# A mixture of experts in blocks of two tiles and of one, written out, in one block with its routing

## What was changed

The slots now come in 39 tiles of 128. They are cut into 15 blocks of two tiles and 9 of one, 24 blocks. Each expert takes one pair block for each full or nearly full 256 of its slots and at most one single block; single blocks stand at 0, 2, ..., 16, pair blocks at 1, 3, ..., 17 and 18 to 23. In a single block the first product is made in plain F32 from the loaded weights, with neither weights nor rows split; the second product is split as before. The slot numbers take more operations (`over`, `counts`, `late`, `shift`, `singles_at`), and the expert list has 39 entries made from 16 ends. The loops are gone: every engine's program is written out for the 24 blocks. GpSimd reads the tile numbers straight from `token_of` and `row_of`, without copies. Routing and experts are one block, with no barrier between them, and share PSUM banks.

```diff
-NB = (TOP * N + E * (BLK - 1)) // BLK
-ST = NB * BT
+ST = (TOP * N + E * (P - 1)) // P
+PAIR_BLOCKS = (ST - E) // BT
+SINGLE_BLOCKS = ST - BT * PAIR_BLOCKS
+BLOCKS = PAIR_BLOCKS + SINGLE_BLOCKS
...
+    pair = [b % 2 == 1 or b >= 2 * SINGLE_BLOCKS for b in range(BLOCKS)]
+    tiles = [BT if p else 1 for p in pair]
...
+                def hidden(b):
+
+                    u = b % 2
+                    if pair[b]:
+                        pe.wait_ge(rows_split, pairs_to[b] + 1)
+                    else:
+                        pe.wait_ge(rows_copied, b - pairs_to[b] + 1)
+                        pe.wait_ge(w1_in[u], 32 * (b // 2 + 1))
+                    for m in range(FT):
+                        part = slice(m * P, (m + 1) * P)
+                        if pair[b] and m % HC == 0:
+                            pe.wait_ge(w1_split, 2 * pairs_to[b] + m // HC + 1)
+                        if b and m % 2 == 0:
+                            pe.wait_ge(hid_full, (b - 1) * FT + m + 2)
+                        for c in range(KC):
+                            if pair[b]:
+                                ins = split_products(nc, ps_h[:, m, :], (w1_hi[:, c, part], w1_lo[:, c, part]),
+                                                     (rows_hi[:, u, c, :], rows_lo[:, u, c, :]), c == 0, c == KC - 1)
+                            else:
+                                ins = t.matmul(ps_h[:, m, 0:P], w1_sb[:, u, c, part], rows_full[:, c, :], start=(c == 0), stop=(c == KC - 1))
+                        if m % 2 == 1:
+                            ins.then_inc(hid_ps, 1)
...
+                turn(0)
+                for b in range(BLOCKS):
+                    hidden(b)
+                    if b + 1 < BLOCKS:
+                        turn(b + 1)
+                    outputs(b)
...
+                high_w2(0, 0)
+                turned_rows(0)
+                high_w1(1)
+                for b in range(BLOCKS):
+                    cols = tiles[b] * P
+                    for m in range(FT):
+                        if m % 2 == 0:
+                            act.wait_ge(hid_ps, b * QUADS + m // 2 + 1)
+                            if b:
+                                act.wait_ge(hid_split, (b - 1) * QUADS + m // 2 + 1)
+                        s.activation(hid[:, m, 0:cols], ps_h[:, m, 0:cols], ACT.Relu, bias=b1_sb[:, b % 2, m:m + 1]).then_inc(hid_full, 1)
+                        if m == 3:
+                            high_w2(b, 1)
+                    if b + 1 < BLOCKS:
+                        turned_rows(b + 1)
+                        if pair[b] and next_pair[b] is not None:
+                            high_w1(next_pair[b])
+                        high_w2(b + 1, 0)
...
+                low_w2(0, 0)
+                low_w1(1)
+                for b in range(BLOCKS):
+                    u, cols = b % 2, tiles[b] * P
+                    for q in range(QUADS):
+                        two = slice(2 * q, 2 * q + 2)
+                        dve.wait_ge(hid_full, b * FT + 2 * q + 2)
+                        if b and q == 0:
+                            dve.wait_ge(y_ps, b * 2)
+                        v.tensor_copy(hid_hi[:, two, 0:cols], hid[:, two, 0:cols]).then_inc(hid_high, 1)
+                        dve.wait_ge(hid_high, b * QUADS + q + 1)
+                        v.tensor_tensor(hid_lo[:, two, 0:cols], hid[:, two, 0:cols], hid_hi[:, two, 0:cols].bitcast(F32),
+                                        ALU.subtract).then_inc(hid_split, 1)
+                        if q == 1:
+                            low_w2(b, 1)
+                    if b + 1 < BLOCKS:
+                        if pair[b + 1]:
+                            low_rows(b + 1)
+                        if pair[b] and next_pair[b] is not None:
+                            low_w1(next_pair[b])
+                        low_w2(b + 1, 0)
...
+                    for s in range(tiles[b]):
+                        v.tensor_tensor(res[:, u, s, :], ps_y[:, s, 0:D], b2_sb[:, u, :], ALU.add).then_inc(y_sb, 1)
...
+                for b in range(BLOCKS):
+                    load_w1(b)
+                    if b < 2:
+                        load_b1(b)
+                        load_w2(b)
+                    else:
+                        load_w2(b)
+                        load_b1(b)
+                    if b:
+                        load_b2(b - 1)
```

More of the change, by code:

```diff
@@ L695, in _ @@
             transpose_xn_tensor(k, pe, ps_xn, tile_ready, pair_ps, pair_sb)
[L698 to L703, removed]
-                               (I["L1_ffn_W1"], I["L1_ffn_W2"], I["L1_ffn_b2"]))
[L705 to L710, removed]
@@ L713, in load_expert @@
[L713 to L728, removed]
@@ L731, in phase_route, with phase_moe @@
-def phase_route(k, layer, w):
-    nc = k.nc
-    name = f"r{layer}"
-    NX = 4
+def phase_moe(k, layer, I, c, cctx):
+    nc = k.nc
+    name = f"m{layer}"
+    NX = 4
+    HC = FT // 2
+    QUADS = FT // 2
+    w_first, w_second, w_b2 = ((I["L0_ffn_w1"], I["L0_ffn_w2"], I["L0_ffn_b2"]) if layer == 0 else
+                               (I["L1_ffn_W1"], I["L1_ffn_W2"], I["L1_ffn_b2"]))
+    pair = [b % 2 == 1 or b >= 2 * SINGLE_BLOCKS for b in range(BLOCKS)]
+    tiles = [BT if p else 1 for p in pair]
+    pairs_to = [sum(pair[:b]) for b in range(BLOCKS + 1)]
+    tiles_to = [sum(tiles[:b]) for b in range(BLOCKS + 1)]
+    tile0 = [BT * pairs_to[b] if pair[b] else BT * PAIR_BLOCKS + b - pairs_to[b] for b in range(BLOCKS)]
+    same_to = [sum(tiles[b % 2:b:2]) for b in range(BLOCKS + 2)]
+    next_pair = [next((a for a in range(b + 1, BLOCKS) if pair[a]), None) for b in range(BLOCKS)]
+    last_pair = [max([a for a in range(b) if pair[a]], default=None) for b in range(BLOCKS)]
+    last_single = [max([a for a in range(b) if not pair[a]], default=None) for b in range(BLOCKS)]
@@ L748, in phase_route @@
[L748 to L763, removed]
@@ L764, in phase_route, with rsb @@
-        ps_xn = ctx.enter_context(nc.psum_tensor("ps_xn_" + name, [P, NX, 512], F32))
+        with ExitStack() as route_ctx:
+            def rsb(nm, shape, dt=F32):
+                return route_ctx.enter_context(nc.sbuf_tensor(f"{nm}_{name}", shape, dt))
+            logit_rows = rsb("logit_rows", [P, 512])
+            logit, prob = rsb("logit", [P, NT, E]), rsb("prob", [P, NT, E])
+            total_p, ratio = rsb("total_p", [P, NT]), rsb("ratio", [P, NT])
+            top, top_i = rsb("top", [P, NT, E]), rsb("top_i", [P, NT, E], U32)
+            pick = rsb("pick", [P, NT, TOP])
+            hot = rsb("hot", [P, TOP, NT, E], BF16)
+            both = rsb("both", [P, NT + 1, E], BF16)
+            over, counts = rsb("over", [P, E, 2 * E]), rsb("counts", [P, E, 2])
+            before, begins = rsb("before2", [P, 2, E, E]), rsb("begins", [P, 2, E])
+            paired, pairs_end, singles_at, shift = rsb("paired", [P, E]), rsb("pairs_end", [P, E]), rsb("singles_at", [P, 1]), rsb("shift", [P, E])
+            late, base, slot_e = rsb("late", [P, NT, E]), rsb("base", [P, NT, E]), rsb("slot_e", [P, TOP, NT, E])
+            slot_f, tile_m, place = rsb("slot_f", [P, TOP, NT]), rsb("tile_m", [P, TOP, NT]), rsb("place", [P, TOP, NT])
+            tile_b = rsb("tile_b", [P, TOP, NT], BF16)
+            at_tile = rsb("at_tile", [P, TOP, NT, ST], BF16)
+            tile_id, tile_i = rsb("tile_id", [P, TOP, NT, ST], BF16), rsb("tile_i", [P, TOP * NT * ST], I32)
+            tile_hot = rsb("tile_hot", [P, TOP, NT, 2, ST], BF16)
+            lane_hot = rsb("lane_hot", [P, TOP, NT, P], BF16)
+            holder, token_f, wrap, empty = (rsb(s, [P, ST]) for s in ("holder", "token_f", "wrap", "empty"))
+            ends, passed, past = rsb("ends", [P, 2 * E]), rsb("passed", [P, ST, 2 * E]), rsb("past", [P, ST])
@@ new lines, in phase_moe @@
+        c.got = cctx.enter_context(nc.sbuf_tensor("got_" + name, [P, NT // FOUR, TOP, FOUR, D], F32))
+        c.fetched = [k.sem(f"fetched{q}_{name}") for q in range(NT // FOUR)]
+        w1_sb = k.xn[:].rearrange("p (u c m) d -> p u c (m d)", u=2, c=KC)
+        w2_sb = k.xnT[:].rearrange("p u (m d) -> p u m d", d=D)
+        b1_sb, b2_sb = k.b1_sb, k.b2_sb
+        w1_hi, w1_lo = sb("w1_hi", [P, KC, F], F32R), sb("w1_lo", [P, KC, F], F32R)
+        w2_hi, w2_lo = sb("w2_hi", [P, FT, D], F32R), sb("w2_lo", [P, FT, D], F32R)
@@ new lines, in phase_moe @@
+        rows = sb("rows", [P, 2, BT, D])
+        rows_hi, rows_lo = sb("rows_hi", [P, 2, KC, BLK], F32R), sb("rows_lo", [P, 2, KC, BLK], F32R)
+        rows_full = sb("rows_full", [P, KC, P])
+        hid = sb("hid", [P, FT, BLK])
+        hid_hi, hid_lo = sb("hid_hi", [P, FT, BLK], F32R), sb("hid_lo", [P, FT, BLK], F32R)
+        res = sb("res", [P, 2, BT, D])
+        ps_xn = ctx.enter_context(nc.psum_tensor("ps_xn_" + name, [P, NX, 512], F32))
+        ps_t = ctx.enter_context(nc.psum_tensor("ps_t_" + name, [P, 512], F32))
@@ L765, in phase_route @@
```

(190 more changed lines are left out.)

278 lines of the change are left out of this document (34 added, 244 removed).

## The program it belongs to

```python
    x = x + _L0_gnn_ref(_layernorm(x, axis=-1), adj, adj, ...)
    x = x + _L0_ffn_ref(_layernorm(x, axis=-1)[None], ...)[0]
    x = x + _L1_gnn_ref(_layernorm(x, axis=-1), adj, adj, ...)
    x = x + _L1_ffn_ref(_layernorm(x, axis=-1)[None], ...)[0]

    def _L0_ffn_ref(x, gate_w, gate_b, w1, b1, w2, b2):
        gate_probs = jax.nn.softmax(x @ gate_w + gate_b, axis=-1)
        top_v, top_i = jax.lax.top_k(gate_probs, K)
        top_w = jax.nn.softmax(top_v, axis=-1)
        out = jnp.zeros_like(x)
        for e in range(E):
            ce = jnp.sum(jnp.where(top_i == e, top_w, 0.0), axis=-1)
            h = jax.nn.relu(jnp.einsum('bsh,hi->bsi', x, w1[e]) + b1[e])
            ye = jnp.einsum('bsi,ih->bsh', h, w2[e]) + b2[e]
            out = out + ce[..., None] * ye
        return out
```

## Where the time went without the edit

| | |
|---|---|
| time, median of 3 (lowest to highest) | 1490.66 us (1489.49 to 1490.73) |
| time of the profiled execution | 1485.55 us |
| its span | 1483.8 us |
| PE busy | 1218.5 us (82%) |
| DVE busy | 1092.2 us (74%) |
| ACT busy | 932.2 us (63%) |
| POOL busy | 467.3 us (31%) |
| mean granted TensorE clock | 0.911 |

### Its profile

How to read it: one execution, slowest core, us unless ns; L and a number is a source line. 1 busy time by engine, 2 the same in 40 slices (tenths; PEclk the granted TensorE clock), 3 DMA queues, 4 the chain that set the end, 5 groups by cost and what they waited for, 6 DMA issues and landing times. The chain is left out here.

```text
span 1483.8 us, 23637 instructions
## 1 busy us (share of the span) xinstructions
PE 1218.5 (82%) x7839; PEld 949.6 (64%) x7839; DVE 1092.2 (74%) x1855; ACT 932.2 (63%) x1146; POOL 467.3 (31%) x528
## 2 busy tenths in 40 slices
PE   5999997389999993559999995489983399999991
PEld 5799996279999993424343442323332199999991
DVE  6557778668898895616759897456788579889884
ACT  4555565246666662289999972599931166666662
POOL 1030000234544543103321522225332234554444
PEclk9999998689999997679999997789995699999996
DMA  9500000457777773203333330158831457777755
GB/s 324 216 1 1 2 1 11 151 172 236 248 250 233 239 215 128 77 29 145 149 132 141 142 144 26 57 202 284 294 127 37 159 182 249 229 254 246 238 167 177
DMA packets 114601, 234.21 MB, mean 158 GB/s; under 512 B 15193, under 2 KB 86257, under 8 KB 104049
## 3 DMA queue, kind: packets, MB, share of 16 engines
q1 hardware_dynamic: 104816, 208.51, 41.5%
q0 software_dynamic: 8832, 24.13, 5.0%
q10 hardware_dynamic: 896, 0.86, 0.3%
HBM read 179.40 MB, written 54.07 MB: 157 GB/s over the span
## 5 line engine op out<-in xcount | busy, mean ns | idle before, releaser
L1101 ACT ACTIVATE hid_x<-ps_hx,b_sb 128x256 f32<-128x256 f32 x368 | 154.6, 473 | 176.8 <-PE ps_hx L963 176.8
L961 PE MATMUL ps_hx<-rows_hi_x,w_hi_x 128*128 128x256 f32 x736 | 205.4, 279 | 2.8 <-DVE rows_lo_x L1126 2.8
L961 PE MATMUL ps_yx<-w_hi_x,hid_hi_x 128*128 128x256 f32 x736 | 207.6, 282 | 0.0
L1476 POOL COPY near<-xn 128x64 f32<-128x64 f32 (+1 forms) x128 | 113.3, 891 | 296.8 <-PE ps_att_enc L1506 168.4
L963 PE MATMUL ps_hx<-rows_hi_x,w_lo_x 128*128 128x256 f32 x736 | 204.9, 278 | 0.0
L962 PE MATMUL ps_hx<-rows_lo_x,w_hi_x 128*128 128x256 f32 x736 | 204.9, 278 | 0.0
L962 PE MATMUL ps_yx<-w_lo_x,hid_hi_x 128*128 128x256 f32 x736 | 203.8, 277 | 0.0
L963 PE MATMUL ps_yx<-w_hi_x,hid_lo_x 128*128 128x256 f32 x736 | 203.7, 277 | 0.0
L1576 DVE TENSOR_TENSOR edge<-edge,adjT 128x2048 f32<-128x2048 f32 x64 | 147.3, 2321 | 56.2 <-ACT edge L1444 56.1
L1438 ACT ACTIVATE edge<-f,f_half 128x2048 f32 x96 | 185.9, 1987 | 0.0
L1444 ACT ACTIVATE edge<-edge 128x4096 f32<-128x4096 f32 x48 | 172.5, 3601 | 0.0
(11 more groups left out here) (286 smaller groups left out, 2768.1 us busy)
## 6 DMA issues: line engine op xcount, KB each, us to landing
kept_dram<-x SPq DMA_DIRECT2D x32, 1024.0 KB, 3.9
x<-kept_dram SPq DMA_DIRECT2D x32, 1024.0 KB, 4.9
xn<-in_L_ffn_w SPq DMA_DIRECT2D x23, 1024.0 KB, 5.8
xnT<-in_L_ffn_w SPq DMA_DIRECT2D x23, 1024.0 KB, 7.2
xn<-in_L_ffn_W SPq DMA_DIRECT2D x23, 1024.0 KB, 5.5
xnT<-in_L_ffn_W SPq DMA_DIRECT2D x23, 1024.0 KB, 7.2
adj_rows<-in_adj SPq DMA_DIRECT2D x16, 1024.0 KB, 5.1
got_c<-results SPq DMA_DIRECT2D x16, 512.0 KB, 7.3
```

Source lines behind the costliest of these rows:

```text
L961: nc.tensor.matmul(out, w_hi, x_hi, start=start, stop=False)
L1101: nc.scalar.activation(hid[:, m, :], ps_h[:, m, :], ACT.Relu, bias=b1_sb[:, u, m:m + 1]).then_inc(hid_full, 1)
L1476: nc.gpsimd.tensor_copy(g.near[:, j % g.NEAR, 0:DH], k.xn[:, j, ds((hp * 2 + q) * DH, DH)]).then_inc(near_ready, 1)
```

## Expected

TensorE was taken to set the pace where the change acts, VectorE close behind. Per layer 33 us saved, 5 lost to stalls, 4 gained at the start: 2 x (33 - 5 + 4) = 64 us, so 1427 us, 1406 to 1455 in 8 of 10.

## Timing with the edit

Run time went up by 2.9%.

The changed kernel takes 1533.1 us (median of 4, 1530.75 to 1534.72) against 1490.1 us for the kernel before in the same comparison: a ratio of 1.029 (95% interval 1.0271 to 1.031). It is 43 us slower, where 64 us faster was forecast.

The account below looks back on a forecast made before the run.

Parts of the forecast that it names:

- Fifteen pair blocks stay at 11.5 us.: Expert stage of each layer: the 15 two-tile blocks keep their TensorE-paced time of 11.5 us each.
- A single block takes 6.6 us: Expert stages: 2.7 us split products, 0.3 transposes, 3.6 plain F32 products; with the pair blocks 232 us a layer, 33 less.
- a stall of 0.6 us: Each single block, waiting on ScalarE and VectorE for second weights' second half and casts: 0.6 us, 5 us a layer.
- The extra block's 2 MB load is hidden.: Expert stages: loading weights for the one added block costs no time.
- 4 us gained a layer at the start.: Layer start: no block boundary and one tile gathered first, less added VectorE operations and longer expert list; 4 us gained.
- The way to the other side: Written-out code and short blocks break overlap; single blocks wait 4 us more, 72 us back, 1499 us; slower 0.08.
- 2 x 28: Both layers' expert stages: 33 us saved a layer by less work, less 5 us of stalls.

## Looking back

### Why the prediction was wrong

The main cause of the slower time: ScalarE, which works in order, stood still for a load that could not come in time. At the end of a pair block it makes the high parts of the first weights of the next pair block, two blocks ahead, and that copy waited on a semaphore that also counted the load of that block's bias. The bias buffer is free only when the ReLUs of the present pair block are done, so the 4 KB load was issued just as ScalarE began to wait for it, behind a 1 MB load, and ScalarE lost 5.5 us nine times in layer 0 (49.6 us) and as much in layer 1. In the kernel before the copy was for the very next block, whose bias buffer had been free for a block. The next, single block's ReLUs stood behind that copy, so TensorE idled 30 us in layer 0, and after five of its nine idle times of 2.0 to 3.9 us the granted clock stood at its half level, with products 0.21 us apart instead of 0.12, for 24 us in all. With the bias loads counted on a semaphore of their own, and nothing else changed, the kernel took 1480.4 us instead of 1533.1, and was 0.7% faster than before. The Trainium skill ("Perfetto Trace Analysis", section "Tensor Engine Instruction") says that ScalarE, VectorE and GpSimd are strictly first in, first out; the trace agrees, with ReLUs whose products began at 372.44 us started at 376.60, behind the copy.

Point by point:

- "Fifteen pair blocks stay at 11.5 us." Wrong by 0.2 to 0.4: undisturbed they take 11.74 us ahead of a single block and 11.94 ahead of another pair, as products start 0.120 us apart instead of 0.113. The cause is where the operands lie in SBUF. In the changed kernel the size of every buffer from the split weights to the hidden values is a multiple of 512 bytes, so they all begin at the same place modulo 512; before, two 16-byte buffers stood between split weights and split rows and set them 64 bytes apart, by my reading of the layout (no trace shows addresses). Two small unused buffers, of 32 and 64 bytes, gave 16 us back once the loads no longer held the kernel up (1447.0 to 1431.2 us). No row of the kernel before shows this term.
- "A single block takes 6.6 us", with a stall of 0.6 us. The sizes of the work were right: the 16 plain F32 products take 3.57 us where 3.6 was forecast, and with the bias loads on their own semaphore and the next pair's first weights loaded first a single block took 7.1 us. The stall was the failed step: single blocks took 11.7 us in layer 0, so the stall was 5.1 us and not 0.6. I followed the second weights' halves and the casts through ScalarE and VectorE, and not the split of the *first* weights, which the change had moved one block earlier against its loads. With the same 11.7 us in both layers, 9 x 2 x (11.7 - 7.2) = 81 us is most of the gap of 106 us to the forecast.
- "The extra block's 2 MB load is hidden." Right for the bytes, wrong for the order. With the bias loads on their own semaphore ScalarE still waited 26.7 us in layer 0 for the first weights of the next pair, because SyncE issued them third of three 1 MB loads, though their buffer had long been free. Loading them ahead of the single block's weights brought 1480.4 down to 1447.0 us, and the same bytes then moved at 249 GB/s over the stage, where the changed kernel moved them at 212.
- "4 us gained a layer at the start." Wrong: the first transpose of layer 0 is 0.9 us later than before. The missing boundary did give something: the first gather starts 0.8 us behind the row numbers and not 4.6. But the row numbers are ready at 295.96 us and not at 289.15. Of these 6.8 us, 2.4 are there before VectorE has the logits, 1.9 come with the added operations on the slot numbers, and 1.8 with the 32 comparisons behind them (7.03 us instead of 5.28), which the forecast took as unchanged; why these are slower, no run tells. The longer expert list is ready 10 us later than before (292.6 instead of 282.6 us), and with it the first weight load (293.7 instead of 283.7).
- The way to the other side was named (each single block waits about 4 us more for weight halves, load or instructions, 1499 us), with a chance of 0.08. It is what happened, with 4.5 us in layer 0 and from a wait that it did not name, the bias's; the slower rhythm came on top. Its price had been worked out, but whether it would happen had not: the order of waits and loads in the diff decides it, and reading off when each load's buffer comes free would have shown it.

With the bias loads on their own semaphore, the next pair's first weights loaded first and the two unused buffers, the kernel takes 1431.2 us, 4 us from the 1427 forecast: the sum of the work was right, and 102 of the 106 us of error are one semaphore, one order of loads and one placement. That it comes so near holds for the expert stages: they take 238 us each, 56 us less than before for the two, as forecast (2 x 28). The 8 us at the two starts never came. Not settled: why products of one layout sometimes start 0.113 and sometimes 0.118 us apart.

### What to carry to other kernels

When a step is moved earlier in a software pipeline, go through everything that its wait counts and ask when each of those loads can be issued at the earliest; here a 4 KB bias that shared a semaphore with a 1 MB weight delayed all that stood behind it on ScalarE and cost 53 us. Issue loads in the order in which they are needed and not in the order of the blocks (33 us here). Forecast a short block from its chain of waits and not from busy times, since it has less work to hide a wait behind; and after a change of buffers look at the distance between the starts of matmuls, which can change with the places alone.

### What the runs showed of the hardware

- The start-to-start time of F32R products of 256 columns, each with its own weights, depends on where the operands lie in SBUF: 0.120 us with all of them at the same place modulo 512 bytes, 0.113 to 0.118 with the rows and hidden values 64 bytes further (the rows are the moving operand of the first product, the hidden values the loaded one of the second), which took 1447.0 us down to 1434.6. The granted clock was 1.00 in both. Only a shift of 64 bytes was tried, alone and with one of 32 bytes ahead of the weights. The Trainium skill ("TensorE: Matmul & The Clock Gate", section "Step-by-step: what each phase is for") says that TensorE has two independent read ports and that loading weights takes no bandwidth from the running product. The runs show only that a product with its weight load takes longer or shorter by address; whether reads get in each other's way, they do not show.
- Loops over blocks of about 11 us each cost nothing against written-out code: 1491.0 against 1489.6 us. The Trainium skill ("Runtime: NRT & Kernel Launch", section "Instruction fetch mechanics") calls run-time control flow expensive; here no cost could be seen (ratio 1.0, 0.9985 to 1.0016), and nearly all of TensorE's blocks took 11.34 us, with no gap at the loops' turns.
